# A gated graph network on one core: n of the early steps in one PSUM bank, two layer tables multiplied later, and the multiplication ahead of new_state in the first four steps

**Trace summary.** One profiled execution on the slowest core, in us unless ns is written; L12 is line 12 of the kernel. 1 busy time (PEld: TensorE's weight loads), 2 busy tenths in 40 slices (PEclk: granted clock), 3 DMA queues, 4 the chain that ended last, 5 costly groups with the idle time before them and its releaser, 6 DMA issues.

```text
span 407.9 us, 6632 instructions
## 1 busy us (share of the span) xinstructions
PE 392.0 (96%) x2123; PEld 210.3 (52%) x2123; DVE 343.9 (84%) x640; ACT 305.3 (75%) x490; POOL 273.9 (67%) x244
## 2 busy tenths in 40 slices
PE   2999899999999999999999999999999999999994
PEld 2544455555555555555555555555555555555552
DVE  4888878887988888889898898988988868787877
ACT  4775787878877697878787777878787677677763
POOL 3496666576768768676867668777867855545645
PEclk9999999999999999999999999999999999999999
DMA  6562556446444727464753456475634343423233
GB/s 202 144 167 56 127 91 141 84 125 116 92 80 85 174 53 180 60 149 80 168 78 67 117 116 146 87 169 62 149 62 78 79 78 60 95 52 55 51 79 103
DMA packets 125151, 42.35 MB, mean 104 GB/s; under 512 B 99062, under 2 KB 125116, under 8 KB 125116
## 3 DMA queue, kind: packets, MB, share of 16 engines
q1 hardware_dynamic: 124496, 41.63, 49.0%
q10 hardware_dynamic: 620, 0.30, 0.3%
HBM read 13.34 MB, written 4.19 MB: 43 GB/s over the span
## 4 chain that ended last, share of the span: by engine, by line
PE 87%; DVE 6%; issue 2%; ACT 2%; DMA 1%; POOL 1%; SPq 0%; DVEq 0%; ACTq 0%; POOLq 0%
PE p_agg L397 16%; PE p_z L416 8%; PE p_z L415 8%; PE p_z L414 8%; PE p_r L414 8%; PE p_r L416 8%; PE p_r L415 8%; PE p_in L416 4%; PE p_in L415 4%; PE p_hn L416 4%; PE p_hn L414 4%; PE p_in L414 4%; PE p_hn L415 4%; DMA h<-in_L_gnn_weight 1%; DVE ru L798 1%
## 5 line engine op out<-in xcount | busy, mean ns | idle before, releaser
L910 POOL TENSOR_TENSOR hT<-h,hT 128x512 f16<-128x512 f32 x77 | 89.5, 1162 | 110.1 <-ACT hT L566 110.0
L920 POOL TENSOR_TENSOR zh<-z,h 128x512 f32<-128x512 f32 (+1 forms) x81 | 112.2, 1385 | 4.5 <-ACT z L560 3.3
L397 PE MATMUL p_agg<-A,hN 128*128 128x256 f16 x640 | 82.9, 273 | 0.0
L508 ACT ACTIVATE agg<-p_agg 128x512 f16<-128x512 f32 x80 | 47.7, 596 | 38.1 <-PE p_agg L397 37.8
L397 PEld LDWEIGHTS p_agg<-A,hN 128*128 128x128 f16 x640 | 62.6, 98 | 24.4 <-issue 0.2
L798 DVE TENSOR_TENSOR ru<-ru,p_in 128x512 f32<-128x512 f32 (+1 forms) x81 | 55.1, 681 | 22.7 <-PE p_in L416 22.5
L560 ACT ACTIVATE z<-p_z,bias_z,scales 128x512 f32<-128x512 f32 x79 | 61.4, 777 | 10.0 <-PE p_z L416 10.0
L553 ACT ACTIVATE ru<-p_r,bias_r,scales 128x512 f32<-128x512 f32 x80 | 60.9, 761 | 2.1 <-PE p_r L416 2.0
L839 DVE SCALAR_TENSOR_TENSOR ru<-p_hn,bias_hn,ru 128x512 f32<-128x512 f32 x80 | 59.3, 742 | 0.6 <-ACT ru L553 0.6
L766 DVE TENSOR_TENSOR agg<-p_agg,agg 128x512 f16<-128x512 f32 x80 | 54.4, 680 | 1.1 <-ACT agg L508 1.1
L566 ACT ACTIVATE hT<-h 128x512 f16<-128x512 f32 x77 | 48.1, 625 | 4.6 <-DVE h L789 2.2
(11 more groups left out here) (135 smaller groups left out, 771.4 us busy)
## 6 DMA issues: line engine op xcount, KB each, us to landing
adj_in<-in_adj SPq DMA_DIRECT2D x16, 512.0 KB, 4.2
xs<-in_x SPq DMA_DIRECT2D x16, 256.0 KB, 4.5
out<-adj_in SPq DMA_DIRECT2D x14, 256.0 KB, 2.5
hN<-hT SPq DMA_TRANSPOSE x77, 3.1
h<-in_L_gnn_weight SPq DMA_DIRECT2D x1, 320.0 KB, 5.7
hT<-hN SPq DMA_TRANSPOSE x16, 3.0
out<-adj_in ACTq DMA_DIRECT2D x1, 256.0 KB, 2.4
out<-h SPq DMA_DIRECT2D x2, 128.0 KB, 2.4
```

The costliest lines, as they stand in the source:

```text
L397: t = nc.tensor.matmul(p_agg[w][:, b * N:(b + 1) * N], hN[:, pair, part, 2 * b + hf, :], A[:, pair, 2 * b + hf, :], start=(m == 0), stop=( ...
L910: nc.gpsimd.tensor_tensor(hT[:, pair, 1, :], h[:, pair, :], hT[:, pair, 0, :], ALU.subtract).then_inc(s_lo, 1)
L920: nc.gpsimd.tensor_tensor(zh[k % 2][:, cols], z[k % 2][:, cols], h[:, slot(k), cols], ALU.mult).then_inc(s_zh, 1)
```

**Timings so far.**

| | before |
|---|---|
| median of 3 runs | 409.26 us (409.22 to 410.36) |
| the profiled execution: time, span | 409.67 us, 407.9 us |
| TensorE matmuls, busy | 392.0 us (96%) |
| TensorE weight loads, busy (beside the matmuls) | 210.3 us (52%) |
| VectorE, busy | 343.9 us (84%) |
| ScalarE, busy | 305.3 us (75%) |
| GpSimd, busy | 273.9 us (67%) |
| chain that ended last, share of TensorE | 87% |
| granted TensorE clock, mean | 0.999 |

**Reference program.**

```python
# x: (32, 256, 128), adj: (32, 256, 256), weight: (5, 128, 128), w_ih, w_hh: (384, 128)
def gru(m, h):
    i_r, i_z, i_n = split(m @ w_ih.T + b_ih)
    h_r, h_z, h_n = split(h @ w_hh.T + b_hh)
    r = sigmoid(i_r + h_r)
    z = sigmoid(i_z + h_z)
    n = tanh(i_n + r * h_n)
    return (1 - z) * n + z * h

A = (adj != 0)
h = relu(layernorm(x))
for l in range(5):
    m = h @ weight[l]
    agg = einsum('bij,bid->bjd', A, m)
    h = gru(agg, h)
out = x + h * nodemask[..., None]
```

**Patch.** n of every step before 17 (CONVERTED) lies in the bank p_s; from step 17 on it alternates between p_y and p_s. The tanh of those steps waits for the new_state before it. The setup multiplies the tables of layers 0 to 2 only; layer 3 is multiplied at the end of step 8 and layer 4 at the end of step 12, both into p_y. The high halves of layers 2, 3 and 4 are made in steps 4, 9 and 13, and the low halves in steps 7, 11 and 15. In steps 1 to 3 VectorE multiplies r with h_n before it makes the new state.

```diff
--- before.py
+++ after.py
@@ -26,6 +26,10 @@
 LAST = [(STEPS - 3, 0, CH), (STEPS - 2, 0, CH), (STEPS - 1, 0, CH // 2), (STEPS - 1, CH // 2, CH)]
 EARLY = 1
 LAST_SPLIT = STEPS - DIRECT - 1
+CONVERTED = 4 * GP + 1
+PRODUCT_AT = (2 * GP, 3 * GP)
+HI_AT = (GP, 2 * GP + 1, 3 * GP + 1)
+LO_AT = (2 * GP - 1, 3 * GP - 1, 4 * GP - 1)
 SUM_AT = (19, 21, 23, 31)
 MASK_AT = (20, 22, 27, 35)
 EPS = 1e-5
@@ -88,7 +92,6 @@
         agg = [sb(f"agg{i}", [128, 2, COLS], FP16) for i in range(2)]
         ru = [sb(f"ru{i}", [128, COLS], FP32) for i in range(2)]
         z = [sb(f"z{i}", [128, COLS], FP32) for i in range(2)]
-        n = [sb(f"n{i}", [128, COLS], FP32) for i in range(2)]
         zh = [sb(f"zh{i}", [128, COLS], FP32) for i in range(2)]
 
 
@@ -116,7 +119,7 @@
         p_z2 = p_y
         p_n = [p_y, p_s]
 
-        p_v = [p_agg[1][:, 0:G3], p_in[:, 0:G3], p_y[:, 0:G3], p_s[:, 0:G3], p_y[:, 0:G3]]
+        p_v = [p_agg[1][:, 0:G3], p_in[:, 0:G3], p_y[:, 0:G3], p_y[:, 0:G3], p_y[:, 0:G3]]
         p_rows = p_agg[1][:, G3:G3 + 70]
         p_max = p_agg[0][:, 0:G3]
 
@@ -242,7 +245,7 @@
 
             if k == STEPS - 1:
                 return (p_s, p_hn)[i]
-            return (p_n if k > GP else n)[k % 2]
+            return p_s if k < CONVERTED else p_n[k % 2]
 
         def before(q):
 
@@ -363,7 +366,7 @@
                 pe.wait_ge(s_copied, 2)
                 layer_weights(0)
                 pe.wait_ge(s_copied, 3)
-                for l in range(1, 4):
+                for l in range(1, 3):
                     layer_weights(l)
                 aggregate(-1)
 
@@ -439,9 +442,6 @@
                         if k == 0:
                             pe.wait_ge(s_weights, 2)
                         products(p_in, 2, V, (ahi, alo), True, True).then_inc(s_pin, 1)
-                        if k == GP - 1:
-                            pe.wait_ge(s_weights, 3)
-                            layer_weights(4)
                         return
                     if first(k):
                         wait(pe, s_ht0, 16 * (pair + 1))
@@ -467,6 +467,10 @@
                     products(p_z, 1, V, (ahi, alo), False, True).then_inc(s_pz, 1)
                     wait(pe, s_u, k)
                     products(p_in, 2, V, (ahi, alo), True, True).then_inc(s_pin, 1)
+                    for l, at in enumerate(PRODUCT_AT, 3):
+                        if k == at:
+                            pe.wait_ge(s_weights, l)
+                            layer_weights(l)
 
             start()
             run(pe, step)
@@ -535,6 +539,8 @@
             def candidate(o, i, cols):
 
                 wait(act, s_u, o + 1 + i)
+                if o < CONVERTED:
+                    wait(act, s_hnew, o)
                 nc.scalar.activation(n_home(o, i)[:, cols], ru[o % 2][:, cols], ACT.Tanh,
                                      bias=bias[:, 2:3], scale=scales[:, 2:3]).then_inc(s_n, 1)
 
@@ -585,7 +591,6 @@
                 state_hi(0)
                 candidate(1, 0, slice(0, COLS))
                 gate_r(2)
-                layer_weights_hi(2)
                 gate_z(2)
                 aggregated_hi(2)
                 state_hi(1)
@@ -609,8 +614,9 @@
                     last_gate(0)
                 elif real(k):
                     gate_z(k)
-                if k == GP - 1 or k == GP:
-                    layer_weights_hi(k)
+                for l, at in enumerate(HI_AT, 2):
+                    if k == at:
+                        layer_weights_hi(l)
                 if p := prepared(k, 1):
                     first_state(*p, range(0, 2))
                 if p := prepared(k, 2):
@@ -832,18 +838,22 @@
                     adjacency_tile(*p)
                 if real(k - 1):
                     minus_n(k, *cuts(k - 1)[0])
-                    new_state(k, *cuts(k - 1)[0])
+                    if k >= GP:
+                        new_state(k, *cuts(k - 1)[0])
                 if real(k):
                     wait(dve, s_phn, k + 1)
                     wait(dve, s_r, k + 1)
                     nc.vector.scalar_tensor_tensor(ru[k % 2][:, :], p_hn[:, :], bias_hn[:, :], ru[k % 2][:, :],
                                                    ALU.add, ALU.mult).then_inc(s_t, 1)
+                if 1 <= k < GP:
+                    new_state(k, *cuts(k - 1)[0])
                 if k == 0:
                     moments_of(3, 1)
                 if k >= GP - 1:
                     aggregated_lo(k)
-                if 2 <= k < L:
-                    layer_weights_lo(k)
+                for l, at in enumerate(LO_AT, 2):
+                    if k == at:
+                        layer_weights_lo(l)
 
             start()
             run(dve, step)
```

**Predicted.** TensorE, busy 96% of the span, was taken to bound the kernel. Ramp -3.1 us, setup +0.2 and table waits +1.05 summed to -1.85 us, giving 407.4 us, range 405.9 to 409.2.

**After the run.** The kernel needs nearly the same time, 0.26% more.

| | before | after |
|---|---|---|
| median of 14 runs each | 409.69 us | 410.68 us |
| ratio after to before | | 1.0026 (95% interval 1.0018 to 1.0035) |
| span of the profiled execution | 407.9 us | 409.6 us |
| TensorE busy | 392.0 us | 391.3 us |
| VectorE busy | 343.9 us | 342.5 us |

The account below looks back on a forecast made before the run.

Parts of the forecast that it names:

- 3.1 us regained in the ramp: Steps 2, 3, 5 and 6: of about 3.8 us of TensorE gaps, about 3.1 us would be won back.
- The p_hn waits of steps 2 and 3: TensorE's 1.9 us ahead of p_hn products would close with multiplication first and n in PSUM; about 0.6 us stays in step 2.
- The waits of steps 5 and 6: Gaps before steps 5 and 6 should close once VectorE's layer table (0.72 us waiting, 0.62 us work) leaves steps 4 and 5.
- The new order in step 3: VectorE multiplying ahead of new_state, with n in PSUM, would close step 3's p_hn gap, the twin of step 2's.
- the table waits: Steps 8, 12 and 16: TensorE waits 0.35 us each for a table's low half formed behind the aggregate, 1.05 us lost.
- the moved products: Same number of products: layer 3 leaves the setup; layers 3 and 4 come to steps 8 and 12, where TensorE is full.
- The saving in the setup: Adjacency tile ready only at 14.70, so the first aggregation comes 0.45 us earlier, not 0.65: 0.2 us lost.
- one bank for n: Costs nothing, since VectorE's order already puts new_state ahead of the next sum.
- The opposite case: GpSimd's and transposes' chain holds aggregations of steps 3 and 4, gaps only move, table waits cost 1.5 us: 410.3 us; slower 0.07.

**Why the prediction was wrong.**

The forecast was 407.4 us with 405.9 to 409.2 as range, a gain of 1.85 us on the 409.26 us that three runs had given for the kernel before; the kernel became 0.99 us slower (409.69 to 410.68 over 14 runs each, ratio 1.0026).

**The main cause.** Moving the two table products and the tables' rounding into later steps costs more than the ramp, steps 1 to 6, gives back. It puts 2.23 us of new time into steps 7 to 16, where TensorE is full: 1.31 us for the two fp32 products of layers 3 and 4 (5.41 us instead of 4.76 in steps 8 and 12) and 0.92 us for three waits for a table at the start of steps 8, 12 and 16. The ramp gives back only 0.86 us of it, of which 0.65 us is the layer 4 product that left it. The rest of the difference, about 0.4 us, falls to the setup and step 0, which have one product fewer: 2.23 - 0.86 - 0.4 = 1.0 us. This last term is a remainder of the medians and was not measured by itself; for the six kernels of the experiments the same remainder is 0.06 to 0.46 us.

The runs split the 0.99 us by part of the change as well. With only the tables moved (and n of steps 5 to 16 in one bank) the kernel was 1.32 us slower than before; n of the first five steps in PSUM besides took 1.19 us off; the new order of VectorE put 0.86 us on. The new order's whole cost comes from step 3: with new_state ahead of the multiplication in that one step again, the kernel took 409.81 us, level with the kernel before (409.74 us beside it). With only TensorE's wait for the tables moved behind three products that don't need them, it took 409.88 us; with the order of all steps and this wait both put right, 408.47 us against 409.48 us.

**The step that failed: 3.1 us regained in the ramp.** It was 0.21 us (6 steps of 4.76 us and, before, a 0.65 us product leave 3.91 us of idle time before and 3.70 us after). By step, from step 1 to step 6, the idle time changed by +0.21, -0.51, -0.61, +1.17, +0.12 and -0.59 us. The sum treated each of TensorE's waits as if its last releaser were its only one, and took the length of each gap as won. Three parts of it:

- The p_hn waits of steps 2 and 3. They did close, 1.9 us to none. The forecast left about 0.6 us in step 2, where 0.78 us stayed, and nothing in step 3, where 0.44 us stayed. So step 2 shortened by 0.51 us and step 3 by 0.61 us beside the product: the next thing in line, the aggregate's low half in step 2 and the first state's transpose in step 3, came at once behind them. And n in PSUM was enough to close them: with the old order in all steps no p_hn product waited either. Before, the new state of step 1 took 1.53 us at 31.09 beside a GpSimd sum of 30.47 to 32.06; in the changed kernel it took 0.68 us at 31.34, with GpSimd's sum of 30.98 to 32.13 beside it. The Trainium skill, page "SBUF — State Buffer", section "Who interferes with whom", says that a VectorE instruction with two SBUF inputs contends with a GpSimd instruction that reads SBUF, and that one with at most one SBUF input, outside the 2-port modes, does not; this trace agrees, with 1.53 us against 0.68 us.
- The waits of steps 5 and 6, put down to a layer's table on VectorE (0.72 and 0.58 us of waiting, 0.62 us of work each). With only the tables moved, steps 4 to 6 took 15.70 us instead of 15.80. The table did stand in the chain to the new state that held step 5, but the second chain ended only 0.58 us ahead of it: with the table gone, the new state waited 1.23 us for GpSimd, whose low half, next sum and z h took 1.16, 1.16 and 1.60 us in a row.
- The new order in step 3, which the sum counted among what closes the gaps. r is late there, because the p_r products stand behind an aggregation (0.87 us) that itself waits 0.43 us for the first transpose (31.05 to 34.1 us). The state of step 2, ready at 34.19, ran at 37.42, behind the multiplication that waited 2.57 us for r. It cost 1.13 us in steps 4 and 5, and 0.9 us of the whole. With the aggregation put behind those products, the new order unchanged, the kernel took 409.26 us: 1.2 us faster than the changed kernel.

**Right: the table waits.** Forecast 0.35 us three times; measured 0.30 us each. The reading that the table's low half follows the aggregate's and TensorE asks for it at the step's start was the true mechanism: with TensorE's wait moved behind the products that don't use the table, 0.85 us came back.

**Right in kind: the moved products.** Two times 0.65 us come into full steps, one 0.65 us leaves the ramp. The saving in the setup was forecast as 0.45 us; the medians leave about 0.4 us for the setup and step 0 together. In single traces it can't be read well, since the weights' arrival alone moved the setup by more than that.

**Right: one bank for n.** The tanh's new wait cost nothing where it can be read: steps 9, 10, 13, 14 and 16, all with n in one bank, take 4.76 us as before, within 0.01 us.

**The opposite case was named, and under-weighted.** The prediction's strongest counter-case was that GpSimd's and the transposes' chain holds the aggregations of steps 3 and 4, so that gaps only move, while the table waits cost 1.5 us, at 410.3 us. The first half is what happened in the main: the aggregation of step 3 did wait for the transpose, and the gaps moved, the largest to the low half that VectorE's order made late. The table waits cost 0.92 us. That 410.3 lies near 410.68 us is partly luck: with nothing regained, 0.2 us lost in the setup and 1.5 us of waits, the case's own terms give 1.7 us more than 409.26, about 411.0 us, and no term is named for the difference. Slower had a chance of 0.07. The low half (1.60 us) and the transpose after it could be followed in the trace of before, the low half ending and the transpose starting at about 30.5:

```profile
30.53 10.10 SPq L260 DMA_TRANSPOSE hN<-hT  x3
...
34.64 1.04 PE L397 MATMUL p_agg<-A,hN 128*128 128x256 f16 x8
```

The first of these three transposes (the line has them merged) landed 3.0 us after its start, at about 33.6, and the aggregation that used it began at 34.64. So about 1.1 us could be won in front of it, however long the gaps were; steps 2 and 3 gave 1.12 us.

**What to carry to other kernels.**

A gap that is to close is worth no more than the slack of the next path that ends there: before a sum of gaps is written, follow each of the other inputs (here a transpose of 3.04 us and GpSimd's list) and cap the gain by the smallest slack. On an in-order engine, put the instruction whose inputs are ready ahead of the one whose input comes late; the same swap can be free in one step and cost 1 us in the next. A wait belongs right in front of the first instruction that needs it, and work moved into a stretch without idle time costs its full length there (0.65 us a product here), while the stretch that it leaves can be held by something else.

**What the runs showed that was not expected.**

TensorE ran at two paces in the setup, whatever the change; the fp32 products of the layer tables show it. One pass took 847 ns in the trace of the kernel before and 486 ns in the changed kernel's. The same instruction in both, by tile (count, minimum, median and maximum ns, first and last start):

```profile
L338 PE MATMUL p_in<-h x2: 847/847/847, 11.9 to 12.6; 128*128 128x384 f32 x2
```

```profile
L341 PE MATMUL p_in<-h x2: 486/486/487, 12.2 to 12.5; 128*128 128x384 f32 x2
```

The profile's rows give a granted clock of 1.00, the level of 2.4 GHz, for this stretch (10 to 15 us) in both. Of the six other kernels two had 847 ns, one both paces and three 486 ns, though their setups hold the same instructions. In each of the eight traces the pace changes once, from the slower to the faster: in the kernel before, the last two such passes, at 14.47 and 14.82 us, took 0.51 and 0.49 us, and in two of the six other kernels the slower pace reached the first aggregation, whose first fp16 products took 0.42 us instead of 0.27. What sets the moment isn't shown. The arrival of the weights, too, varied among the eight traces: the first transpose that needs the layers' weights started between 7.24 and 8.73 us. So the starts of steps in two single traces can differ by more than this change is worth, while the step lengths from step 7 on repeat within 0.02 us; that is why the causes were read from the lengths.
